# Row-wise exponent and PE-turned probabilities in the causal attention of a token, attention and expert tower

### Which function is being tuned?

```python
h = tok_layer(x)                      # embedding, 16-head attention over all keys, norms, feed-forward
h = h + attn(layernorm(h))
h = h + top1_moe(layernorm(h))        # 8 experts

def attn(x):                          # 16 heads of 16 columns
    Q, K, V = heads(x @ WQ + bQ), heads(x @ WK + bK), heads(x @ WV + bV)
    scores = einsum('bhqd,bhkd->bhqk', Q, K) / sqrt(16)
    scores = where(tril, scores, -100000.0)
    Z = einsum('bhqk,bhkd->bhqd', softmax(scores), V)
    return einsum('bhsd,de->bse', Z, WO) + 16 * bO
```

### What was edited?

In att a head is scored once, with queries on the partitions. DVE reduces each half of the queries to its negated maximum, ACT takes the exponent of each half with that maximum as bias and writes it to SBUF, PE turns the three 128x128 blocks of probabilities, and DVE (even heads) or ACT (odd heads) copies them from PSUM. The factor of the scores goes into WQ and bQ, once. The heads of att get new slots, two in three slots, and its value products slots 9, 15, 21 and 27 after its first. The turned maxima of att, the second mask and the second scoring fall away. In tok the computation stays. Not shown below: buffers that are shared otherwise, and the waits' counts, which now run for tok and att apart.

```diff
 TURNED_SLOT = [7, 8, 9, 10, 12, 13, 14, 15, 17, 18, 19, 20, 21, 22, 23, 24]
-VALUE_SLOT = [12, 17, 22, 27]
+SPREAD = [3 * (h // 2) + h % 2 for h in range(16)]
+ATT_FILL, ATT_EXP, ATT_TURN = SPREAD, [n + 1 for n in SPREAD], [n + 3 for n in SPREAD]
+VALUE_SLOT = {"tok": [12, 17, 22, 27], "att": [9, 15, 21, 27]}
...
-STEADY_VECTOR = 41
+STEADY_VECTOR = 37
...
+        negatt = sb("negatt", [P, T, H])
+        prob_rows = sb("prob_rows", [P, 2, S + P])
+        blockmax = sb("blockmax", [P, T, H])
...
+                if s == "att":
+                    if n in ATT_EXP:
+                        h = ATT_EXP.index(n)
+                        after(act, att_maxed, count(i, 1, H, h + 1))
+                        after(act, att_turned, count(i, 1, H, h - 1))
+                        for t in range(T):
+                            cols = slice(t * P, t * S + P)
+                            ins = act.activation(prob_rows[:, h % 2, cols], bank[h % 2][:, cols], ACT.Exp,
+                                                 bias=negatt[:, t, h:h + 1])
+                        ins.then_inc(att_exped, 1)
+                    if n in ATT_TURN and ATT_TURN.index(n) % 2:
+                        h = ATT_TURN.index(n)
+                        g, r = h // 4, h % 4
+                        after(act, att_turned, count(i, 1, H, h + 1))
+                        after(act, ctx_done, run_count(s, i, G, g - 1))
+                        act.activation(prob[:, g % 2, r, P:], bank[3][:, P:], ACT.Copy).then_inc(evicted[1], 1)
+                    copy_ctx(s, i, n)
+                    return
...
+                if s == "att":
+                    if n in ATT_FILL:
+                        h = ATT_FILL.index(n)
+                        after(dve, att_filled, count(i, 1, H, h + 1))
+                        for t in range(T):
+                            ins = dve.tensor_reduce(negatt[:, t, h:h + 1], bank[h % 2][:, t * P:t * S + P], AX_X, ALU.max,
+                                                    negate=True)
+                        ins.then_inc(att_maxed, 1)
+                    if n in ATT_TURN and ATT_TURN.index(n) % 2 == 0:
+                        h = ATT_TURN.index(n)
+                        g, r = h // 4, h % 4
+                        after(dve, att_turned, count(i, 1, H, h + 1))
+                        after(dve, ctx_done, run_count(s, i, G, g - 1))
+                        dve.tensor_copy(prob[:, g % 2, r, P:], bank[2][:, P:]).then_inc(evicted[0], 1)
+                    return
...
+                        const(dve.tensor_scalar(wq_sb[:], wq_sb[:], SCALE, None, ALU.mult))
+                        const(dve.tensor_scalar(rows[:, ROWS["bQ"], :], rows[:, ROWS["bQ"], :], SCALE, None, ALU.mult))
...
+            def keys_of(s, h, a, b):
+                return KS[s][:, h // 2, h % 2, a:b]
+
+            def operands_ready(s, i, h):
+                for turn_of in (2 * (h // 4), 2 * (h // 4) + 1):
+                    turn_left(pe, s, i - 1 if s == "att" else i, 0, turn_of)
+
+            def score_rows(s, h, tile):
+                causal = s == "att"
+                for t in range(T):
+                    col, keys = (t * P, (t + 1) * P) if causal else (t * S, S)
+                    ins = pe.matmul(tile[:, col:col + keys], QS[s][:, h // 2, t * P:(t + 1) * P],
+                                    keys_of(s, h, 0, keys), start=True, stop=not causal)
+                    if causal:
+                        d = col + t * P
+                        ins = pe.matmul(tile[:, d:d + P], identb[:], maskq[:], start=False, stop=True)
+                return ins
+
             def core(s, i, n):
                 causal = s == "att"
-                seq = i - 1 if causal else i
+                if s == "att":
+                    if n in ATT_TURN:
+                        h = ATT_TURN.index(n)
+                        tile, k = bank[2 + h % 2], h % 2
+                        after(pe, att_exped, count(i, 1, H, h + 1))
+                        if h < 2 and not (isinstance(i, int) and i == B):
+                            after(pe, probs, count(i, 0, H, H - 1 + h))
+                        else:
+                            after(pe, evicted[h % 2], count(i, 1, H // 2, h // 2))
+                        for c, a in ((256, 0), (384, 128), (128, 256)):
+                            ins = pe.transpose(tile[:, c:c + P], prob_rows[:, k, a:a + P], ident[:])
+                        ins.then_inc(att_turned, 1)
+                    if n in ATT_FILL:
+                        h = ATT_FILL.index(n)
+                        after(pe, att_exped, count(i, 1, H, h - 1))
+                        if h < 2 and not (isinstance(i, int) and i == B):
+                            after(pe, maxed, count(i, 0, H, H))
+                            after(pe, negT_ready, count(i, 0, G, G))
+                        operands_ready(s, i, h)
+                        score_rows(s, h, bank[h % 2]).then_inc(att_filled, 1)
+                    value(s, i, n)
+                    return
...
                     before_kind, before_index = RING[place - 2]
-                    if before_kind == "S":
-                        after(pe, maxed, run_count(s, i, H, before_index + 1 - (H if place < 2 else 0)))
+                    if place < 2:
+                        after(pe, att_exped, count(i, 1, H, 0))
+                    elif before_kind == "S":
+                        after(pe, maxed, ring_count(s, i, H, before_index + 1))
                     else:
-                        after(pe, negT_ready, run_count(s, i, G, before_index + 1 - (G if place < 2 else 0)))
+                        after(pe, negT_ready, ring_count(s, i, G, before_index + 1))
                     if kind == "S":
-                        h = index
-                        for turn_of in (2 * (h // 4), 2 * (h // 4) + 1):
-                            turn_left(pe, s, seq, 0, turn_of)
-                        for t in range(T):
-                            col, keys = (t * P, (t + 1) * P) if causal else (t * S, S)
-                            ins = pe.matmul(tile[:, col:col + keys], QS[s][:, h // 2, t * P:(t + 1) * P],
-                                            KS[s][:, h // 2, h % 2, 0:keys], start=True, stop=not causal)
-                            if causal:
-                                d = col + t * P
-                                ins = pe.matmul(tile[:, d:d + P], identb[:], maskq[:], start=False, stop=True)
+                        operands_ready(s, i, index)
+                        ins = score_rows(s, index, tile)
...
-                        if causal:
-                            ins = pe.matmul(tile[:, col:col + P], identb[:], maskk[:], start=False, stop=True,
-                                            skip_group_check=True)
                     ins.then_inc(scores, 1)
-                if n in VALUE_SLOT:
-                    g = VALUE_SLOT.index(n)
-                    after(pe, values_ready[s], count(seq, 0, 1, 1))
-                    after(pe, probs, run_count(s, i, H, 4 * g + 4))
+                value(s, i, n)
+
+            def value(s, i, n):
+                causal = s == "att"
+                if n in VALUE_SLOT[s]:
+                    g = VALUE_SLOT[s].index(n)
+                    after(pe, values_ready[s], count(i, 1 if causal else 0, 1, 1))
+                    if causal:
+                        for k in range(2):
+                            after(pe, evicted[k], count(i, 1, H // 2, 2 * g + 2))
+                    else:
+                        after(pe, probs, probs_count(s, i, 4 * g + 4))
```

More of the change, by code:

```diff
@@ L105, in lm_tower_kernel @@
         maskq = sb("maskq", [P, P], BF16)
-        maskk = sb("maskk", [P, P], BF16)
         before = sb("before", [P, P], BF16)
@@ L126, in lm_tower_kernel @@
         bo16 = sb("bo16", [P, D])
-        ids_i = sb("ids_i", [NT, P], I32)
-        ids_f = sb("ids_f", [NT, P])
-        ids_n = sb("ids_n", [NT, P])
         idx_all = sb("idx_all", [P, NT + T], I32)
@@ L144, in lm_tower_kernel @@
         KS = {s: sb(f"KS_{s}", [P, NB, 2, S], F32R) for s in ("tok", "att")}
-        blockmax = sb("blockmax", [P, 3, H])
+        negatt = sb("negatt", [P, T, H])
+        prob_rows = sb("prob_rows", [P, 2, S + P])
+        blockmax = sb("blockmax", [P, T, H])
         negmax = sb("negmax", [P, T, H])
-        negmaxT = sb("negmaxT", [P, G, S + P], F32R)
+        negmaxT = sb("negmaxT", [P, G, S], F32R)
         prob = sb("prob", [P, 2, 4, 512])
@@ L164, in lm_tower_kernel @@
         h1b = sb("h1b", [P, T, D])
+        ids_i, ids_f, ids_n = resid[0:NT, 0, 0:P].bitcast(I32), h1[0:NT, 0, 0:P], h1[0:NT, 1, 0:P]
         empty = h1b[:].rearrange("p t d -> p (t d)")[:, 0:ROW]
@@ L215, in lm_tower_kernel @@
         pool_step = sem("pool_step")
+        att_filled, att_maxed, att_exped = sem("att_filled"), sem("att_maxed"), sem("att_exped")
+        att_turned = sem("att_turned")
+        evicted = [sem("evicted_even"), sem("evicted_odd")]
         ring_filled = sem("ring_filled")
```

(80 more changed lines are left out.)

### Where does the old version spend its time?

One profiled execution on the slowest core, in us unless ns is written; L12 is line 12 of the kernel. 1 busy time (PEld: TensorE's weight loads), 2 busy tenths in 40 slices (PEclk: granted clock), 3 DMA queues, 4 the chain that ended last, 5 costly groups with the idle time before them and its releaser, 6 DMA issues.

```text
span 1682.2 us, 33066 instructions
## 1 busy us (share of the span) xinstructions
PE 1470.0 (87%) x10193; PEld 1145.5 (68%) x10193; DVE 856.4 (51%) x2276; ACT 742.1 (44%) x1484; POOL 368.5 (22%) x1184
## 2 busy tenths in 40 slices
PE   4689898989898989898989999998989693999898
PEld 3467676768686767676777777777777472566565
DVE  3254656565656565656665656565656352121121
ACT  3445454555545454545454545464636240211211
POOL 3111122222222222222213132222222211011011
PEclk9799999999999999999999999999999875999999
DMA  5200000000000000000000000000000202222420
GB/s 148 78 1 8 7 14 6 13 6 11 6 7 6 8 6 8 6 8 6 8 6 14 0 14 0 14 0 14 0 14 0 61 2 87 71 75 70 141 73 1
DMA packets 39952, 42.83 MB, mean 25 GB/s; under 512 B 13781, under 2 KB 34769, under 8 KB 39920
## 3 DMA queue, kind: packets, MB, share of 16 engines
q1 hardware_dynamic: 34176, 30.69, 6.1%
q0 software_dynamic: 5744, 11.73, 2.6%
HBM read 30.95 MB, written 16.91 MB: 28 GB/s over the span
## 4 chain that ended last, share of the span: by engine, by line
PE 55%; issue 13%; DVE 11%; POOL 10%; DMA 4%; ACT 3%; POOLq 2%; SPq 1%; DVEq 0%; ACTq 0%
PE bank L1220 7%; PE bank L1005 7%; PE bank L1264 7%; PE bank L1120 7%; PE bank L1073 4%; PE bank L1088 4%; PE bank L1045 4%; PE bank L1024 3%; DMA scaled<-in_L_ffn_b_dram 3%; PE bank L1063 2%; DVE stats L735 2%; PE bank L998 2%; POOL corr L456 2%; POOL corr L455 2%; POOL corr L454 2%
## 5 line engine op out<-in xcount | busy, mean ns | idle before, releaser
L759 DVE TENSOR_REDUCE blockmax<-bank 128x2 f32<-128x512 f32 (+1 forms) x512 | 313.7, 622 | 221.9 <-PE bank L1045 118.5
L580 ACT ACTIVATE prob<-bank 128x512 f32<-128x512 f32 (+1 forms) x512 | 273.9, 542 | 302.3 <-PE bank L1073 150.5
L1045 PE MATMUL bank<-KS_tok,QS_tok 128*128 128x256 f32 x512 | 130.4, 345 | 55.1 <-DVE blockmax L759 54.4
L1045 PE MATMUL bank<-KS_att,QS_att 128*128 128x128 f32 (+1 forms) x512 | 145.6, 346 | 4.1 <-DVE blockmax L759 4.1
L1045 PEld LDWEIGHTS bank<-KS_tok,QS_tok 128*128 128x128 f32 x512 | 85.2, 205 | 88.6 <-DVE blockmax L759 70.3
L695 ACT ACTIVATE hid<-bank,mb_sb 128x512 f32<-128x512 f32 x64 | 44.0, 687 | 206.1 <-PE bank L1252 206.1
L1220 PE MATMUL bank<-feats,w_sb 128*128 128x256 f32 x512 | 127.9, 393 | 1.1 <-ACT feats L678 1.1
L572 ACT ACTIVATE negmaxT<-bank 4x256 fp32r<-4x256 f32 (+1 forms) x128 | 53.0, 414 | 169.5 <-PE bank L1053 169.5
L1024 PE MATMUL bank<-identr,xq_parts 128*128 128x128 f32 x800 | 105.4, 257 | 21.5 <-ACT xq_parts L619 11.5
L1066 PE MATMUL bank<-negmaxT,identr 128*128 128x512 f32 x256 | 121.3, 474 | 2.7 <-ACT negmaxT L572 0.4
L1120 PE MATMUL bank<-w_sb,hid 128*128 128x256 f32 x512 | 121.5, 381 | 1.0 <-issue 1.0
(11 more groups left out here) (198 smaller groups left out, 2749.1 us busy)
## 6 DMA issues: line engine op xcount, KB each, us to landing
w_sb<-in_L_ffn_W_dram SPq DMA_DIRECT2D x8, 1024.0 KB, 6.9
expert_slots<-h1b POOLq DMA_DIRECT2D x1, 4160.0 KB
xe<-expert_slots SPq DMA_DIRECT2D x8, 520.0 KB, 3.7
out_dram<-h2row SPq DMA_DIRECT2D x16, 256.0 KB, 2.2
feats<-in_L_ffn_W_dram SPq DMA_DIRECT2D x4, 1024.0 KB, 5.9
mw<-in_L_ffn_W_dram SPq DMA_DIRECT2D x4, 1024.0 KB, 8.7
w_sb<-in_L_tok_w_dram SPq DMA_DIRECT2D x2, 1024.0 KB, 10.7
scaled<-in_L_ffn_b_dram SPq DMA_DIRECT2D x8, 128.0 KB, 7.4
```

The costliest lines, as they stand in the source:

```text
L580: act.activation(prob[:, g % 2, r, a:], bank[2 + h % 2][:, a:], ACT.Exp, scale=SCALE).then_inc(probs, 1)
L759: dve.tensor_reduce(dst, src, AX_X, ALU.max).then_inc(maxed, 1)
L1045: ins = pe.matmul(tile[:, col:col + keys], QS[s][:, h // 2, t * P:(t + 1) * P], KS[s][:, h // 2, h % 2, 0:keys], start=True, stop=not causal)
```

### How long did it take before?

| what | value |
|---|---|
| median of 3 runs | 1680.88 us (1677.37 to 1681.17) |
| the profiled execution, its span | 1683.98 us, 1682.2 us |
| PE busy | 1470.0 us, 87% |
| PE weight loads busy | 1145.5 us, 68% |
| DVE busy | 856.4 us, 51% |
| ACT busy | 742.1 us, 44% |
| POOL busy | 368.5 us, 22% |
| mean granted TensorE clock | 0.949 |
| chain that ended last | PE 55%, issue 13%, DVE 11%, POOL 10%, DMA 4% |

### What was expected?

The prediction took PE to set the time in the causal stage. From 1681 us it subtracted 52 for saved PE work and added 15 for delays and clock: about 1643 us, 8 times in 10 between 1605 and 1688.

### Did it help?

Slower: a run takes 2.7% more time than it did.

The changed kernel takes 1725.48 us (median of 4 runs, 1722.57 to 1728.08) against 1679.12 us; the ratio is 1.027, with a 95% interval of 1.0252 to 1.0289. It is slower by 46 us.

What follows compares the result with a forecast made beforehand.

Steps and rivals of the forecast that it cites:

- PE saves about 6 us an iteration: Causal stage: PE loses second scorings and turned maxima, gains three transposes a head; about 6 us of PE saved an iteration.
- Three transposes of a head take 0.33 us: PE's added turns of probabilities in att: 0.33 us a head, at the rate of the norm's transposes, 0.44 us for four.
- Of that, 3.5 us reach the end: About 2.5 us becomes PE idle time beneath the norm; 3.5 us an iteration counts, some 52 us over 15 iterations.
- one norm's chain: From residual sum to turned normalised rows, through DVE and POOL; PE only fills the gap, about 2.5 us of saving lost.
- Delays of turns and a lower clock cost 1 us an iteration: Other DVE and ACT work delays some turns, longer PE gaps may lower its clock: 1 us an iteration, 15 us in all.
- ACT's work for a head: Exponents split in two plus half the copies: ACT estimated at 0.9 us a head, from 491 ns before.
- The way to the slower side: a wait of 0.4 us per head, to 1710 us: Late maxima and exponents make PE wait 0.4 us or more a head, 6 us an iteration: about 1710 us; slower 0.17.

### Why was the prediction wrong?

The forecast was 1643 us, 38 us faster; measured were 1725 us against 1679, 46 us slower (ratio 1.027). The loop's parts are named below by PE's landmarks: the query projection of the causal stage, the output projection of the token layer, and its feed-forward.

**The main cause.** The change takes 5.3 us of work an iteration from PE, hardly any of it from the path, and two costs came on top. The first is order. DVE takes its work in program order, and in one slot the new maxima and the copy of a causal head stand ahead of the normalisation of the token layer's context, for which PE waits 1.2 us at the next transposes. With that normalisation moved ahead, and nothing else, the stretch from the query projection to the output projection fell from 24.55 us (24.06 where the clock was high) to 22.69 us (22.72 before) and the time to 1714 us. The second is the clock. PE, with less to do, stood idle in many short waits between the query projection and the feed-forward, and there its granted clock now fell to the lower of its two levels; in the kernel before it fell between the feed-forward's second layer and the next query projection, where it cost little. With useless transposes in those waits the change took 1702 us, 23 us less, although PE did more. With both repairs it took 1680.4 us, a ratio of 1.0003 (0.9993 to 1.0012) to the kernel before. So about 23 us of the loss is the clock and about 22 us the order; the two together are all of it. The split depends on which repair comes first: the order alone gave 11 us, as the stretches of low clock then grew, and the transposes on top of it 34.

**PE saves about 6 us an iteration: right.** At the same mean clock of 0.98, PE is busy 69.67 us in an iteration after and 74.95 before, 5.3 us less. Three transposes of a head take 0.33 us, as forecast.

**Of that, 3.5 us reach the end: the step that failed.** It took the waits of DVE and ACT for PE, summed over an iteration, as a sign that PE sets the time everywhere outside one norm's chain. Three iterations at the same mean clock show what PE's work was worth: of the kernel before, of the change with the normalisation moved ahead, and of the change with both repairs. Columns are window, length, then busy us and count of PE, PEld, DVE, ACT, POOL, the granted clock, the DMA share and GB/s.

```profile
772.77:855.00 82.23, 74.95 (x584) 60.68 (x584) 49.99 (x135) 42.96 (x88) 20.39 (x70) 0.98 0.03 7
```

```profile
362.31:444.51 82.20, 69.39 (x540) 57.00 (x540) 53.43 (x151) 47.74 (x108) 20.34 (x70) 0.98 0.03 9
```

```profile
275.61:357.84 82.23, 74.27 (x584) 60.69 (x583) 53.52 (x151) 47.72 (x108) 20.35 (x70) 0.98 0.04 10
```

PE is busy 74.95, 69.39 and 74.27 us, and the length is the same within 0.03 us. The traces show where the saving went. In the kernel before, the first norm's chain was not the only one through DVE and POOL beneath the causal heads. The router's norm has another, earlier in the same iteration; the chain that ended last, in order of time (start us, length us, work):

```profile
783.24 0.75 DVE stats L735 x2
...
785.19 0.20 POOL corr L454
...
790.10 0.23 POOL shift_h L459
```

PE work beneath it was as free as that beneath the first norm. Behind it, up to the output projection, the path then moved to the helpers: ACT was busy 7.93 of 11.39 us before and 11.45 of 13.00 after, and the exponents queue behind its copies of the stacked keys. Among the feed-forward matmuls, from the first pair to the second layer, PE's work fell by 1.4 us (16.06 to 14.70) and the stretch at the high clock by 0.33 us (16.48 to 16.16). Seven second scorings went from there, but six heads' turns and, by the new schedule, three more first scorings came, and PE's idle time grew from 0.4 to 1.5 us: it waited 1.0 us for DVE's copy of the token layer's stacked queries and 0.5 us for ACT's copy of probabilities. With the causal DVE and ACT work cut to 8 columns, so that both engines had less work than before the change, the one iteration whose clock stayed high among the feed-forward matmuls took 80.98 us against 82.23: a gain of 1.3 us, not 3.5.

**Delays of turns and a lower clock cost 1 us an iteration: right in kind, too small.** An iteration of 83.6 us, where the clock's fall hits nothing, stands against 82.2 before: between the query and the output projection 1.4 us were lost, 0.2 us in the next stretch, and 0.3 us gained at the feed-forward. The clock adds 1.7 us, to a mean of 85.32. (The mean before is 82.53, so the excess is 2.8 us.) ACT's work for a head was estimated at 0.9 us and took 1.1. The delay was also sought in the wrong place. Heads were hardly late for PE: its waits for their exponents were 0.8 us in the middle iteration, and 1.1 and 1.9 us in two others. Late was the token layer's own chain, behind the heads in DVE's order.

**The way to the slower side: a wait of 0.4 us per head, to 1710 us.** The sign of that case came true and not its mechanism. Neither the dependent steps of a head nor its two banks cost the 46 us, as the kernel with both repairs has them all and loses nothing. Whether they are part of why it gains nothing either is not shown.

**Placement.** Starting the causal heads five slots later to relieve the stretch between the query and the output projection made it 1756 us. In the first half of that stretch DVE and PE wait for POOL's chain of the router's norm in any case, and heads fit beneath it; in their new place the first norm's stretch took 3 us more. That the heads alone did this is not shown, as the clock fell there too: the stretch took 16.2 us at a granted clock of 1.00, 18.2 at 0.86, and 14.5 with the heads in their first place.

**What stays open.** Why the low clock lay behind the start of the feed-forward's second layer in the kernel before, which also waits about 1 us at the first norm, and not in the stretches ahead of it, is open: the runs do not separate which waits decide it. It is shown that filling all the long waits keeps the clock at 1.00 from the query projection to the feed-forward, and that with one filled it falls elsewhere.

The Trainium skill, in "TensorE: Matmul & The Clock Gate", section "Part 1: The HAM clock gate (the "warmup" mystery)", says that the gate passes either half of the clock's pulses or all, by how busy PE has been. The traces agree: in the stretch behind the waits the granted clock was 0.50 for 3.75 us, which is 1.2 GHz, and 1.00 with the waits filled, which is 2.4 GHz. The Trainium skill, in "Trainium Kernel Development and Optimization", section "Performance Expectations", calls matmul busy time a bad metric for the distance to the roofline. No run here measures that distance, but the share was no guide to the time either: PE's busy share fell from 87% to 81% while the time grew, and rose again to 86% with fillers while it fell.

### What carries over to other kernels?

A share of 87% for one engine does not tell what an instruction of it is worth; take the stage, find which wait ends last in it, and count a saving only there. When work moves from PE to DVE and ACT, look at what stands behind it in their program order, above all another stage's chain, and put that first. In a kernel whose PE work shrinks, the low clock can move to where PE sets the time: read the granted clock by stretches before and after such a change. Here one fall among the feed-forward matmuls made 5.3 us of 3.6, which is more than the 1.4 us of PE work that this stretch and the next had saved.

### What did the runs show of the hardware?

The clock fell although no single wait of PE in the loop's middle was long. With the normalisation moved ahead, the waits between the output projection and the feed-forward were 1.1, 1.1, 1.0 and 1.5 us in a late iteration, with PE busy 9.66 of 14.51 us, and the next 3.75 us ran at 0.50. The stretch from the first feed-forward pair to the second took 6.47 us there instead of 3.59.

The same program does not always fall at the same place. With one DVE call moved, the iterations took 82.2 us early in the loop and 85.3 us later, in one execution; in an early one the fall lies in the first norm's stretch (granted clock 0.88), where the chain is on POOL, and costs nothing: the stretch takes 14.5 us either way. In the change itself, of thirteen iterations three have a costly fall ahead of the output projection alone (25.64 instead of 24.05 us), eight at the feed-forward alone (5.0 to 5.3 instead of 3.6 us), one has both and one neither.

The fall is in the kernel before too, between the feed-forward's second layer and the next query projection, where PE waits for other engines. That stretch takes 28.8 to 29.7 us there at granted clocks of 0.88 to 0.94; in the change it takes 28.89 us at 1.00.

Short instructions do not get cheap with their width: exponents of 8 columns took 278 ns, against 375 ns for 128 and 484 ns for 256; maxima 161 ns against 288 and 415.
